# Two heads in each Gram product of a fused attention and recurrence block, other slots, and preparations in another order

## The chip, the cores and the metric

The kernel runs on one core of one Trainium2 chip. The metric is the device time of one launch in microseconds. Engines are called TensorE (PE; its weight loads PEld), VectorE (DVE), ScalarE (ACT), GpSimd (POOL) and SyncE (SP), which issues the DMAs.

## The reference, cut to what matters

Eight images of 96 channels and 64x64 pixels in float32 go through two residual blocks. Only the first of them touches the change:

```python
x = x + mdta(_gn(x))        # channel attention, 4 heads of d = 24 channels
x = x + rwkv(_gn(x))        # two-directional recurrence over 4096 pixels

def mdta_forward(x, ...):
    qkv = dwconv3x3(conv1x1(x, w_qkv), w_qkv_dw)
    q, k, v = jnp.split(qkv, 3, axis=1)
    q = l2norm(q.reshape(b, HEADS, d, hw))
    k = l2norm(k.reshape(b, HEADS, d, hw))
    attn = jax.nn.softmax(jnp.einsum('bhds,bhes->bhde', q, k) * temperature, axis=-1)
    out = conv1x1(jnp.einsum('bhde,bhes->bhds', attn, v).reshape(b, c, h, w), w_proj)
    kvf = dwconv3x3(conv1x1(out, w_kv), w_kv_dw)
    ...
    return conv1x1(jnp.einsum('bhde,bhes->bhds', attn, vf)..., w_projf)
```

A head needs the products of its own 24 query rows with its own 24 key rows, and the squares of each row for the two norms.

## The kernel before, in words

**Slots.** Images are worked in a software pipeline. One pass of `step` takes image b0 through the attention block while b1 and b2, the images before it, are in the recurrence, and bn, the next one, is loaded and normalised. A pass has 60 slots (`PERIOD`). Each engine's program is written out slot by slot, in order, from tables of slot numbers: `UNIT_SLOT`, `ATT`, `GN1`, `STATS_SLOT`, `LOAD_SLOT`, `SPLIT_SLOT` and `BESIDE` (for a pair of chunks of the recurrence, its `pairs` slot and how many slots later each operation stands). No scheduler moves anything: an engine does its slots in order, and semaphores make it wait.

**Convolution stage, slots 0 to 32.** In each slot `qk_chunk` makes 128 positions of q and k, 192 columns, by 21 half-precision products on TensorE (L643). ScalarE's `evacuate_qk` (L886) copies them into `qkT`. One slot later `gram_chunk` multiplies them in float32 into the PSUM bank `GRAM`: q against q and k (96x192, L690), and k against k (96x96, L691). The trace shows each of these float32 products as two instructions. In the order of TensorE a slot is: the convolution of chunk i, then (at four slots) a unit of v (`v_unit`), then the Gram product of chunk i-1, then projections of the recurrence. There are three banks for chunks and units, two of them where a group norm holds the third.

**Stage behind it, slots 33 to 59.** TensorE makes v's other chunks (`v_chunk`) and the output of the attention block (`out_chunk`); between them `attention` runs a chain over the engines: VectorE takes the diagonals of the Gram products (`norms`), GpSimd raises them to -1/2, TensorE spreads the key norms over the partitions (L722), VectorE makes the logits (L1189 to L1198), ScalarE the exponentials (L892), VectorE the attention matrix `bd` (L1201, L1203), TensorE the factors (L725, L726) and, after another trip through VectorE, the matrices and their largest entry (L730, L734). VectorE does the scans and most products of the recurrence all the while (a scan of 512 columns, x2, takes 2.46 us).

**Start.** x's first image is loaded. VectorE takes its statistics, scales it, and prepares the weights: GpSimd's `partition_all_reduce` gives the largest entries over the partitions (L1032); VectorE multiplies the 1x1 and the 3x3 weights into `comp` (96x2592, L1431), and splits them into a half-precision part and a rest, `wq_a` and `wq_b` (L1433, L1434). ScalarE and VectorE split x in four batches (`split_x`: two ACTIVATEs, then a subtraction on VectorE, L1168), and SP copies the parts into the other partitions (`put_x`, six DMAs a batch; `pack` and `pack_v` do it for the weights). TensorE and ScalarE begin image 0 only when all this has been signalled (`su_dve` at `SETUP_DVE`, L1445). GpSimd clears x's images, and v's images behind its power step (L1037, L1057).

Of the kernel before, what the change touches and what calls it, by code (L numbers as in the profile page):

```python
# [37 lines left out]
D = C // HEADS  # L38
TAPS = 9
# [11 lines left out]
PARAMS = (("ident", C), ("gavg", C), ("center", C), ("chan_avg", C), ("head_mask", C), ("wpfT", C), ("kvrT", 3 * C),  # L51
          ("dw2", TAPS), ("dwv", TAPS), ("tempc", 1), ("lng", 1), ("lnb", 1), ("wdec", 1), ("uc", 1))
# [32 lines left out]
UNIT_SLOT = [6, 7, 20, 21]  # L85
# [4 lines left out]
BESIDE = {'pairs': [9, 17, 24, 31, 36, 44, 51, 60], 'max': 0, 'diff': 1, 'exp': 2, 'scan': 4, 'weigh': 5, 'sums': 6, 'den': 6, 'num': 7, 'y': 8, 'r': 8, 'sigmoid': 9, 'gate': 11, 'centre': 12, 'square': 12, 'var': 13, 'rstd': 14, 'norm': 15, 'wo': 16, 'last': 17}  # L90
# [29 lines left out]
ATT = {'norms': 34, 'logits': 35, 'softmax': 36, 'factors': 36, 'taps': 37, 'matrices': 38, 'largest': 39, 'split': 40}  # L120
GN2 = dict(stats=0, mean=1, spread=2, var=3, scale=4, bias=5, copied=6, r=20)
GN1 = {'stats': 20, 'mean': 23, 'spread': 24, 'var': 25, 'scale': 26}
STREAM = 2
STATS_SLOT = [3, 4, 12, 16]
LOAD_SLOT = [0, 1, 5, 8, 14, 18, 48, 51]
KEEP_SLOT = 22
SPLIT_SLOT = [45, 48, 51, 54]
# [74 lines left out]
def build(nc, x, params, setup_params, dw_qkv, pix_mask_in, out):  # L202
    ctx = ExitStack()
    with ctx:
# [11 lines left out]
        ident, gavg, center, chan_avg, head_mask, wpfT, kvrT, dw2, dwv, tempc, lng, lnb, wdec, uc = (  # L216
# [15 lines left out]
        dws, rinv = sb("dws", [C, TAPS]), sb("rinv", [C, 2])  # L232
# [10 lines left out]
        logits, bd, m1 = sb("logits", [C, C]), sb("bd", [C, C]), sb("m1", [C, C])  # L243
        expd, rk_diag, rk_row = logits, bd, m1
# [22 lines left out]
        GRAM, SMALL = bank[2], bank[3]  # L267
# [40 lines left out]
        nn_max, amax_sb = sem("amax_step"), sem("amax_copied")  # L308
# [135 lines left out]

        def asrows(t):
# [3 lines left out]
        N_CONST = 3  # L449
        SETUP_DVE = 17  # L450
# [5 lines left out]
        def _(sp):  # L456
# [40 lines left out]
            def pack_v():  # L497
                sp.dma_start(wv_a[C:128, :], wv_a[0:THIRD, :]).then_inc(w_put, 16)
                sp.dma_start(wv_b[C:128, :], wv_a[THIRD:2 * THIRD, :]).then_inc(w_put, 16)
                sp.dma_start(wv_c[0:THIRD, :], wv_a[2 * THIRD:C, :]).then_inc(w_put, 16)  # L500
# [4 lines left out]
            sp.dma_start(setup, setup_params).then_inc(const_in, 16)  # L505
# [67 lines left out]

            put_x(FIRST[0], 0)
            sp.wait_ge(su_dve, 14)
            pack(wq_a, wq_b, wq_c, w_put)
# [17 lines left out]
        def _(pe):  # L594
# [69 lines left out]
            def v_unit(b, u, b1, bn):  # L664

                r0, r1 = band_rows(u)
# [19 lines left out]
            def gram_chunk(b, i):  # L686
# [3 lines left out]
                pe.matmul(GRAM[0:C, 0:QK], r[:, 0:C], r[:, 0:QK], start=(i == 0), stop=False)  # L690
# [28 lines left out]
            def attention(b, slot):  # L719
                if slot == ATT["logits"]:  # L720
                    pe.wait_ge(dk_ready, b + 1)
                    pe.matmul(SMALL[0:C, 0:C], ones[0:C, 0:C], rk_diag[:], start=True, stop=True).then_inc(rk_ps, 1)  # L722
# [776 lines left out]
```

## Time and profile before

| | |
|---|---|
| median of three runs | 1899.61 us (1893.59 to 1899.66) |
| profiled execution, its own time | 1893.84 us |
| span of the profiled execution, first to last instruction | 1891.9 us |
| TensorE busy in the span | 1561.0 us (83%) |
| VectorE busy | 1502.8 us (79%) |
| ScalarE busy | 996.3 us (53%) |
| GpSimd busy | 38.5 us (2%) |
| mean granted TensorE clock | 0.933 of full speed |

The span is that of one execution seen by the profiler; 1.9 us of the execution's own time lie outside it. Busy shares are averages over the start, eight images and the end, and say little of a single stage.

### The profile page before, as it was taken

To read this page: it belongs to the slowest core of one execution; us is meant where nothing else is said; L and a number is where in the kernel's file an instruction comes from. 1 tells how busy PE (TensorE), PEld (TensorE's weight loads), DVE (VectorE), ACT (ScalarE), POOL (GpSimd) and SP (SyncE) were. 2 spreads that over 40 slices of the span, in tenths; PEclk is the share of its full clock that TensorE was granted. 3 is DMA by queue.
4 is the path that set the end of the run, shared out by engine and by line. 5 is a ranking of instruction groups with operands and counts; after the bars stand their busy time and mean duration, and the time that the engine had idled before them with its cause. 6 is when DMAs were issued, how large, how long until landed. Compare 5 with 4: busy or idle time off the path is not lost. (4 is left out here: it accounts for less than half of the span.)

```text
span 1891.9 us, 26388 instructions
## 1 busy us (share of the span) xinstructions
PE 1561.0 (83%) x9860; PEld 1034.0 (55%) x9860; DVE 1502.8 (79%) x2073; ACT 996.3 (53%) x1205; POOL 38.5 (2%) x37
## 2 busy tenths in 40 slices
PE   0799988998988998988988898898989898886135
PEld 0795775466744775456744676456754576432011
DVE  5424488997889788887889878898789778898896
ACT  1222254665546654655547565565547565456465
POOL 5000000000000000000000000000000000000000
PEclk9999999999999999899999999899999999886557
DMA  3303210220212120220212120130212111100001
GB/s 79 87 26 84 54 51 21 60 73 10 68 40 79 42 69 21 60 66 18 68 35 65 54 64 22 52 85 17 68 30 63 29 28 41 32 17 17 0 0 33
DMA packets 41073, 86.45 MB, mean 46 GB/s; under 512 B 11856, under 2 KB 18800, under 8 KB 38640
## 3 DMA queue, kind: packets, MB, share of 16 engines
q1 hardware_dynamic: 40944, 84.73, 16.5%
q8 instruction: 81, 1.33, 0.3%
q14 instruction: 48, 0.39, 0.1%
HBM read 36.19 MB, written 12.58 MB: 26 GB/s over the span
## 5 line engine op out<-in xcount | busy, mean ns | idle before, releaser
L643 PE MATMUL banks<-wq_a,x_a 128*128 128x192 f16 (+1 forms) x2376 | 415.7, 247 | 52.4 <-DVE cols L1445 29.9
L643 PE MATMUL banks<-wq_b,x_b 128*128 128x192 f16 (+1 forms) x2376 | 415.2, 246 | 0.0
L886 ACT ACTIVATE qkT<-banks,pix_mask 128x192 f32<-128x192 f32 (+1 forms) x264 | 109.3, 417 | 438.0 <-PE banks L643 437.9
L643 PEld LDWEIGHTS banks<-wq_a,x_a 128*128 128x128 f16 (+1 forms) x2376 | 235.8, 99 | 86.3 <-issue 48.1
L643 PEld LDWEIGHTS banks<-wq_b,x_b 128*128 128x128 f16 (+1 forms) x2376 | 234.1, 99 | 32.9 <-issue 32.8
L1326 DVE TENSOR_TENSOR_SCAN q_run<-ax,q_run,bx 96x512 f32<-96x512 f32 x128 | 157.2, 1268 | 100.6 <-ACT ax L987 98.3
L643 PE MATMUL banks<-v_a,a_a 128*96 128x512 f16 x576 | 224.4, 390 | 0.1
L643 PE MATMUL banks<-v_b,a_b 128*96 128x512 f16 x576 | 223.0, 387 | 0.0
L635 PE MATMUL banks<-xs,kvr_scaled 96*96 96x512 f32 x256 | 128.5, 629 | 47.6 <-ACT kv L876 40.9
L1157 DVE SCALAR_TENSOR_TENSOR v_acc<-xn_m,dws,v_acc 96x378 f32<-96x378 f32 (+3 forms) x256 | 140.2, 593 | 27.4 <-ACT v_acc L914 26.9
L1362 DVE TENSOR_TENSOR_SCAN o_run<-cols,o_run,kv 96x512 f32<-96x512 f32 x128 | 157.2, 1268 | 2.3
L1342 DVE TENSOR_TENSOR_SCAN p_run<-ax,p_run,bx 96x512 f32<-96x512 f32 x128 | 156.6, 1264 | 0.0
L765 PE MATMUL banks<-hbuf,par 96*96 96x512 f32 x128 | 81.7, 773 | 88.1 <-DVE hbuf L1295 87.9
L643 PE MATMUL banks<-x_a,wq_a 128*96 128x512 f16 x360 | 150.3, 417 | 3.2 <-DVE low L1247 3.2
L981 ACT ACTIVATE bx<-dk,cols 96x1024 f32<-96x1024 f32 x64 | 73.3, 1146 | 144.6 <-DVE p_run L1348 86.1
L643 PE MATMUL banks<-x_b,wq_b 128*96 128x512 f16 x360 | 149.4, 415 | 0.0
L690 PE MATMUL banks<-qkT 128*96 128x192 f32 x528 | 131.9, 331 | 5.5 <-ACT qkT L886 5.5
L973 ACT ACTIVATE rden<-q_run 96x1024 f32<-96x1024 f32 x64 | 67.4, 1053 | 111.7 <-DVE q_run L1334 111.7
L643 PEld LDWEIGHTS banks<-v_a,a_a 128*96 128x96 f16 x576 | 72.0, 125 | 69.2 <-issue 19.9
L643 PE MATMUL banks<-wq_c,x_c 96*128 96x192 f16 (+1 forms) x792 | 109.4, 246 | 0.0
L643 PEld LDWEIGHTS banks<-v_b,a_b 128*96 128x96 f16 x576 | 72.2, 125 | 67.5 <-issue 17.9
L635 PEld LDWEIGHTS banks<-xs,kvr_scaled 96*96 96x96 f32 x256 | 38.9, 170 | 95.5 <-ACT kv L876 46.9
(179 smaller groups left out, 2766.6 us busy)
## 6 DMA issues: line engine op xcount, KB each, us to landing
xst<-x SPq DMA_DIRECT2D x56, 384.0 KB, 3.7
xs<-x SPq DMA_DIRECT2D x15, 768.0 KB, 7.4
x_b<-x_a SPq DMA_DIRECT2D x32, 195.0 KB, 2.5
x_c<-low SPq DMA_DIRECT2D x96, 65.0 KB, 2.0
out<-xs SPq DMA_DIRECT2D x8, 768.0 KB, 4.3
out<-xs SPq DMA_DIRECT2D x14, 384.0 KB, 4.0
v_b<-v_a SPq DMA_DIRECT2D x16, 195.0 KB, 2.5
v_c<-low SPq DMA_DIRECT2D x48, 65.0 KB, 2.1
```

The lines of the kernel that those rows point to most:

```text
L635: pe.matmul(side(proj_of(times, which), d), kvr_scaled[:, which * C:(which + 1) * C], xslot(b, chunk_of(j, d)), start=True, stop=True).the ...
L643: mm = pe.matmul(dst, stationary, moving, start=(i == 0), stop=(i == n - 1))
L690: pe.matmul(GRAM[0:C, 0:QK], r[:, 0:C], r[:, 0:QK], start=(i == 0), stop=False)
L765: pe.matmul(bank[6 + d][0:C, :], center, hbuf[:, d * CHUNK:(d + 1) * CHUNK], start=True, stop=True).then_inc(hc_done, 1)
L886: act.activation(qkT[0:m, i % QRING, :], QBANK[RING_BANK["q", i]][0:m, 0:QK], ACT.Copy, scale=pix_mask[0:m, i:i + 1]).then_inc(qk_evac, 1)
L973: act.activation(halves(rden[:]), before_t(q_run), ACT.Ln).then_inc(ln_den, 1)
L981: act.activation(bx[:], dk[:], ACT.Relu, bias=rw, scale=-1.0)
L1157: dve.scalar_tensor_tensor(out=acc, in0=src, scalar=dws[:, t:t + 1], in1=acc, op0=ALU.mult, op1=ALU.add).then_inc(taps_done[u % 2], 1)
L1326: dve.tensor_tensor_scan(after_t(q_run, d), direction(ax, d), direction(bx, d), start(q_run, d), ALU.mult, ALU.add).then_inc(q_ready, 1)
L1342: dve.tensor_tensor_scan(after_t(p_run, d), direction(ax, d), direction(bx, d), start(p_run, d), ALU.mult, ALU.add).then_inc(p_ready, 1)
L1362: dve.tensor_tensor_scan(after_t(o_run, d), rw.to_broadcast([C, CHUNK]), kslice(b, 0, j, d), start(o_run, d), ALU.add, ALU.max).then_inc(o ...
```

## The change

**Gram products by two heads.** The rows of the 1x1 and 3x3 weights are ordered on the host so that the 192 columns of a chunk stand as two groups: the queries and keys of heads 0 and 1, and those of heads 2 and 3 (`GROUPS` = 2). `gram_chunk` makes two 96x96 products, each group against itself, where it made a 96x192 and a 96x96 one. In each product the wanted query-key blocks stand beside others, which nothing reads, and the diagonal holds the norms of queries and keys. The steps behind it follow: `norms` is one product and one sum over both groups; logits, exponentials and the attention matrix are made in two halves of 48 columns; the factors take four products in place of two.

**Other slots.** v's units move from slots 6, 7, 20, 21 to 4, 5, 18, 19; the second and fourth pair of the recurrence from 17 and 31 to 18 and 30; `den` and `num` of each pair a slot earlier; the logits from 35 to 36, the factors from 36 to 37; the first group norm of the next image a slot later, with some loads.

**Preparations.** The maxima over the partitions are found by TensorE (a product of `ones` with a diagonal matrix, then a maximum along the row on VectorE) and no more by GpSimd. `comp`, `wq_a` and `wq_b` stand ahead of all splits of x but the first; SP packs them ahead of x's first batch. TensorE waits for them (`LOW_DVE`) and for x's first batch alone, and ScalarE's image 0 begins behind its four splits of x. GpSimd clears v's images when `su_dve` reaches `LOW_DVE`. `ones` stands in for the matrix of 1/96 in the variance, whose factor 1/96 moves into ScalarE's Ln.

```diff
-UNIT_SLOT = [6, 7, 20, 21]
+UNIT_SLOT = [4, 5, 18, 19]
...
-ATT = {'norms': 34, 'logits': 35, 'softmax': 36, 'factors': 36, 'taps': 37, 'matrices': 38, 'largest': 39, 'split': 40}
+ATT = {'norms': 34, 'logits': 36, 'softmax': 36, 'factors': 37, 'taps': 37, 'matrices': 38, 'largest': 39, 'split': 40}
...
+            sp.wait_ge(su_dve, CAST_DVE)
+            pack(wq_a, wq_b, wq_c, w_put)
             put_x(FIRST[0], 0)
-            sp.wait_ge(su_dve, 14)
-            pack(wq_a, wq_b, wq_c, w_put)
+            sp.wait_ge(su_dve, V_DVE)
             pack_v()
...
-                pe.matmul(GRAM[0:C, 0:QK], r[:, 0:C], r[:, 0:QK], start=(i == 0), stop=False)
-                pe.matmul(GRAM[0:C, QK:QK + C], r[:, C:QK], r[:, C:QK], start=False, stop=(i == NQ - 1)).then_inc(gram, 1)
+                for g in range(GROUPS):
+                    mm = pe.matmul(group(GRAM[0:C, :], g, C), group(r, g, C), group(r, g, C), start=(i == 0 and g == 0),
+                                   stop=(i == NQ - 1 and g == GROUPS - 1))
+                mm.then_inc(gram, 1)
...
-            pe.wait_ge(su_dve, SETUP_DVE)
-            pe.wait_ge(w_put, 128)
...
+            pe.wait_ge(su_dve, LOW_DVE)
+            pe.wait_ge(w_put, 80)
             step(FIRST[0], None, None, FIRST[1])
...
-                    act.activation(expd[:], logits[:], ACT.Exp, bias=att[:, 6:7], accum_out=att[:, 7:8]).then_inc(ex_ready, 1)
+                    for g in range(GROUPS):
+                        ex = group(logits, g, GCOLS)
+                        e = act.activation(ex, ex, ACT.Exp, bias=att[:, 6 + g:7 + g], accum_out=att[:, 2 + g:3 + g])
+                    e.then_inc(ex_ready, 1)
...
+            act.wait_ge(su_dve, TAPS_DVE)
+            step(FIRST[0], None, None, FIRST[1])
             act.wait_ge(su_dve, SETUP_DVE)
-            step(FIRST[0], None, None, FIRST[1])
...
-            pool.wait_ge(su_dve, 2)
-            pool.partition_all_reduce(cols[:, 1:3], cols[:, 8:10], C, RMAX).then_inc(su_pool, 1)
...
-            pool.wait_ge(su_pool, 2)
+            pool.wait_ge(su_pool, 1)
             rstd(0, FIRST[0])
+            pool.wait_ge(su_dve, LOW_DVE)
             for im in (v_a, v_b, v_c):
```

**TensorE, a Gram product of the first image.** Before, the last products of a chunk (`wq_c`), the two Gram products and the next chunk's first product:

```order
L643 MATMUL banks<-wq_b,x_b 128x192
L643 MATMUL banks<-wq_c,x_c 128x192 x3
L690 MATMUL banks<-qkT 96x192 [waits qk_evac]
L691 MATMUL banks<-qkT 96x96
L643 MATMUL banks<-wq_a,x_a 128x192 [waits qk_evac,x_put0]
```

With the change the same place reads so (L659 is the convolution's line, L710 the Gram product's):

```order
L659 MATMUL banks<-wq_b,x_b 128x192
L659 MATMUL banks<-wq_c,x_c 128x192 x3
L710 MATMUL banks<-qkT 96x96 [waits qk_evac]
L710 MATMUL banks<-qkT 96x96
L659 MATMUL banks<-wq_a,x_a 128x192 [waits qk_evac,x_put0]
```

Both products of the Gram step now have 96 columns; nothing else stands between the chunks.

**VectorE, the preparations.** Before, from the inverse scales (`rinv`) and v's weights (`wv`) to the splits of x (`low`):

```order
L1424 RECIPROCAL rinv<-cols 96x2
L1425 TENSOR_SCALAR kv<-kv,rinv 96x96 [waits setup_dve]
L1426 MEMSET wv_c 96x48 [waits setup_dve]
L1427 CAST wv_a<-kv 96x96
L1428 TENSOR_TENSOR wv_b<-kv,wv_a 96x96 [waits setup_dve]
L1429 TENSOR_SCALAR dws<-par,rinv 96x9
L1431 SCALAR_TENSOR_TENSOR kv<-kv,cols 96x2592 [waits setup_dve]
L1433 CAST wq_a<-kv 96x2592 [waits setup_dve]
L1434 TENSOR_TENSOR wq_b<-kv,wq_a 96x2592 [waits setup_dve]
L1168 TENSOR_TENSOR low<-xn_m,x_a 96x16x64 [waits x_hi_ready,xn_ready,setup_dve]
L1168 TENSOR_TENSOR low<-xn_m,x_a 96x16x64 [waits x_put0,x_hi_ready,xn_ready]
```

With the change (L1468 is `comp`, L1472 and L1474 `wq_a` and `wq_b`, L1478 the scaled weights of v, L1202 a split of x):

```order
L1468 SCALAR_TENSOR_TENSOR kv<-kv,cols 96x2592 [waits const_in,setup_dve]
L1472 CAST wq_a<-kv 96x2592 [waits composed]
L1202 TENSOR_TENSOR low<-xn_m,x_a 96x16x64 [waits x_hi_ready,xn_ready,setup_dve]
L1474 TENSOR_TENSOR wq_b<-kv,wq_a 96x2592
L1475 TENSOR_SCALAR cols<-cols 96x1 [waits setup_dve]
L1476 TENSOR_SCALAR cols<-cols 96x1 [waits setup_dve]
L1477 RECIPROCAL rinv<-cols 96x2 [waits setup_dve]
L1478 TENSOR_SCALAR kv<-kv,rinv 96x96 [waits setup_dve]
L1479 CAST wv_a<-kv 96x96 [waits setup_dve]
L1480 TENSOR_TENSOR wv_b<-kv,wv_a 96x96 [waits setup_dve]
L1481 TENSOR_SCALAR par<-par,rinv 96x9 [waits setup_dve]
L1202 TENSOR_TENSOR low<-xn_m,x_a 96x16x64 [waits x_hi_ready,xn_ready,setup_dve]
```

The large products and the first split moved ahead of v's weights; the other three splits of x stay behind v's weights (two more follow the last row).

**ScalarE, early slots of a late image.** Before, slots 5 to 7, from the reciprocal root of a variance (`sq`) on, with the chunks' evacuations (`qkT`), v's units (`xn_m`, `v_acc`), the denominators (`rden`) and the keys (`kv`):

```order
L944 ACTIVATE sq<-banks,cols 96x1024 [waits var_done]
L946 ACTIVATE sq<-sq 96x1024 [waits ln_var]
L886 ACTIVATE qkT<-banks,pix_mask 128x192 [waits gram,qk_conv]
L913 ACTIVATE xn_m<-banks 96x448 [waits v_split,x_split,v_point]
L914 ACTIVATE v_acc<-banks,dws 96x384
L973 ACTIVATE rden<-q_run 96x1024 [waits y_ready,den_ready]
L975 ACTIVATE rden<-rden 96x1024 [waits ln_den]
L886 ACTIVATE qkT<-banks,pix_mask 128x192 [waits gram,qk_conv]
L913 ACTIVATE xn_m<-banks 96x512 [waits v_split,x_split,v_point]
L914 ACTIVATE v_acc<-banks,dws 96x384
L876 ACTIVATE kv<-banks,kvr_bias 96x2x512 [waits kv_proj,ev_ready,bias_copied]
```

With the change, from slot 4 to slot 7:

```order
L917 ACTIVATE qkT<-banks,pix_mask 128x192 [waits gram,qk_conv]
L947 ACTIVATE xn_m<-banks 96x448 [waits v_split,x_split,v_point]
L948 ACTIVATE v_acc<-banks,par 96x384
L917 ACTIVATE qkT<-banks,pix_mask 128x192 [waits gram,qk_conv]
L947 ACTIVATE xn_m<-banks 96x512 [waits v_split,x_split,v_point]
L948 ACTIVATE v_acc<-banks,par 96x384
L978 ACTIVATE sq<-banks,cols 96x1024 [waits var_done]
L980 ACTIVATE sq<-sq 96x1024 [waits ln_var]
L1007 ACTIVATE rden<-q_run 96x1024 [waits y_ready,den_ready]
L1009 ACTIVATE rden<-rden 96x1024 [waits ln_den]
L917 ACTIVATE qkT<-banks,pix_mask 128x192 [waits gram,qk_conv] x2
L907 ACTIVATE kv<-banks,kvr_bias 96x2x512 [waits kv_proj,ev_ready,bias_copied]
```

The second unit, the root and the denominators now stand behind one evacuation (slot 5), and the evacuations of slots 6 and 7 follow them without other work between.

## Rows read from the trace of the kernel before

**Rows 1.** Windows: span; busy us (count) of PE, PEld, DVE, ACT, POOL; clock; DMA.

```profile
63.70:136.50 72.80, 72.80 (x798) 71.50 (x796) 23.86 (x53) 18.66 (x43) 0.55 (x1) 1.00 0.14 40
...
838.70:950.00 111.30, 101.62 (x868) 81.64 (x866) 88.86 (x130) 63.21 (x88) 1.09 (x2) 1.00 0.18 47
950.00:1052.10 102.10, 88.62 (x368) 46.06 (x368) 92.42 (x125) 60.18 (x63) 0.70 (x1) 0.95 0.21 56
```

**Rows 2.** What TensorE waited for in image 4, its convolution stage, 838.7 to 950.

```profile
PE banks L635 <- ACT kv L876: 4.7, 4, 1.7
PE banks L643 <- DVE gn L1099: 1.3, 1, 1.3
PE banks L643 <- ACT qkT L886: 1.3, 1, 1.3
```

**Rows 3.** What TensorE waited for in the stage behind it, 950 to 1052.1.

```profile
PE banks L734 <- DVE bd L1219: 2.9, 1, 2.9
PE banks L725 <- DVE bd L1203: 2.8, 1, 2.8
```

**Rows 4.** Timeline of all engines at the start: start, us, engine, line.

```profile
26.71 0.59 POOL L1037 TENSOR_TENSOR gn<-gn,cols 96x1 f32<-96x1 f32 x1 [6.80 <-issue]
27.27 3.67 POOL L1057 MEMSET v_a<- 128x4294 f16 x1
27.34 0.15 DVE L1097 TENSOR_SCALAR gn<-gn 96x1 f32<-96x1 f32 x1 [10.47 <-POOL gn L1037]
...
27.66 10.54 DVE L1416 TENSOR_SCALAR cols<-cols 96x2 f32<-96x2 f32 x1
...
34.50 3.67 POOL L1057 MEMSET v_c<- 96x4294 f16 x1
...
40.54 1.24 ACT L865 ACTIVATE xn_m<-xs,gn 96x1024 f32<-96x1024 f32 x1 [10.33 <-DVE low L1168]
40.61 0.27 DVE L1425 TENSOR_SCALAR kv<-kv,rinv 96x96 f32<-96x96 f32 x1
...
41.59 2.92 DVE L1431 SCALAR_TENSOR_TENSOR kv<-kv,cols 96x2592 f32<-96x2592 f32 x1
...
44.54 1.50 DVE L1433 CAST wq_a<-kv 96x2592 f16<-96x2592 f32 x1
...
46.08 2.85 DVE L1434 TENSOR_TENSOR wq_b<-kv,wq_a 96x2592 f16<-96x2592 f32 x1
...
47.26 1.97 SPq L495 DMA_DIRECT2D wq_c<-wq_a  x3
...
56.48 1.22 DVE L1168 TENSOR_TENSOR low<-xn_m,x_a 96x1024 f16<-96x1024 f32 x1 [2.57 <-DMA x_c<-low]
...
58.54 0.34 PE L643 MATMUL banks<-wq_a,x_a 128*128 128x192 f16 x1 [29.89 <-DVE cols L1445]
...
61.87 0.34 PE L643 MATMUL banks<-wq_a,x_a 128*128 128x192 f16 x1
...
62.17 0.42 ACT L886 ACTIVATE qkT<-banks,pix_mask 128x192 f32<-128x192 f32 x1 [5.86 <-PE banks L643]
...
63.70 0.49 PE L690 MATMUL banks<-qkT 128*96 128x192 f32 x2
```

**Rows 5.** Timeline of TensorE, one Gram product and the next chunk.

```profile
705.07 0.49 PE L690 MATMUL banks<-qkT 128*96 128x192 f32 x2
705.40 0.33 PE L691 MATMUL banks<-qkT 128*96 128x96 f32 x2
705.56 0.25 PE L643 MATMUL banks<-wq_a,x_a 128*128 128x192 f16 x1
```

**Rows 6.** Timeline of the weight loads (PEld), one Gram product.

```profile
702.89 0.33 PEld L691 LDWEIGHTS banks<-qkT 128*96 128x96 f32 x2
```

**Rows 7.** What VectorE waited for, 950 to 1052.1.

```profile
DVE m L1189 <- PE banks L722: 2.4, 1, 2.4
```

**Rows 8.** The exponentials on ScalarE: ns shortest/median/longest, first and last start.

```profile
L892 ACT ACTIVATE logits<-logits,att x8: 374/374/375, 145.7 to 1604.1; 96x96 f32<-96x96 f32 x8
```

More of the change, by code:

```diff
@@ L38 @@
 D = C // HEADS
+GROUPS = 2
+GCOLS = C // GROUPS
 TAPS = 9
@@ L664, in v_unit @@
             def v_unit(b, u, b1, bn):
+                if u == 0 and not before(b):
+                    pe.wait_ge(su_dve, TAPS_DVE)
+                    pe.wait_ge(wv_put, 48)
                 r0, r1 = band_rows(u)
@@ L720, in attention @@
                 if slot == ATT["logits"]:
+                    if not before(b):
+                        pe.wait_ge(su_dve, SETUP_DVE)
                     pe.wait_ge(dk_ready, b + 1)
-                    pe.matmul(SMALL[0:C, 0:C], ones[0:C, 0:C], rk_diag[:], start=True, stop=True).then_inc(rk_ps, 1)
+                    pe.matmul(SMALL[0:C, 0:C], ones[0:C, 0:C], diag, start=True, stop=True).then_inc(rk_ps, 1)
                 if slot == ATT["factors"]:
                     pe.wait_ge(bd_ready, b + 1)
-                    pe.matmul(SMALL[0:C, 0:C], wkpT[:], bd[:], start=True, stop=True)
-                    pe.matmul(SMALL[0:C, C:QK], bd[:], wpfT, start=True, stop=True).then_inc(m_ps, 1)
+                    for g in range(GROUPS):
+                        pe.matmul(SMALL[0:C, g * GCOLS:(g + 1) * GCOLS], group(wkpT, g, C), attn_of(g), start=True, stop=True)
+                    for g in range(GROUPS):
+                        mm = pe.matmul(SMALL[0:C, C:QK], group(attn, g, C), group(wpfT, g, C), start=(g == 0),
+                                       stop=(g == GROUPS - 1))
+                    mm.then_inc(m_ps, 1)
                 if slot == ATT["matrices"]:
@@ L1190, in attention @@
                     dve.wait_ge(rk_sb, b + 1)
-                    dve.scalar_tensor_tensor(out=logits[:], in0=GRAM[0:C, C:QK], scalar=att[:, 8:9], in1=rk_row[:],
-                                             op0=ALU.mult, op1=ALU.mult).then_inc(lg_step, 1)
+                    dve.wait_ge(rs_ready, 2 * b + 1)
+                    for g in range(GROUPS):
+                        lg = dve.scalar_tensor_tensor(out=by_head(group(logits, g, GCOLS)), in0=keys_of(group(GRAM[0:C, :], g, C)),
+                                                      scalar=att[:, 8 + g:9 + g], in1=by_head(group(rk_row, g, GCOLS)),
+                                                      op0=ALU.mult, op1=ALU.mult)
+                    lg.then_inc(lg_step, 1)
                     dve.wait_ge(lg_step, 3 * b + 1)
```

183 lines of the change are left out of this document (107 added, 76 removed).

## The prediction

> **What bounds the kernel now.** The busy shares of the whole span (TensorE 83%, VectorE 79%) name no bound, so I read them by stretch, then the waits of each stretch, then the timeline of the start. Of image 0's convolution stage TensorE is busy 72.80 of 72.80 us: there only its own work counts. In the same stage of image 4, where two older images are in the recurrence, it is busy 101.62 of 111.30 us and VectorE 88.86; in the stage behind it VectorE is busy 92.42 of 102.10 us and TensorE 88.62 [rows 1]. So the convolution stage goes at TensorE's pace, and the stage behind it closer to VectorE's. TensorE's idle time in the first is a set of short waits of 1.0 to 1.7 us for ScalarE's evacuations or a bank [rows 2]; in the second it waits 2.8 us for the attention matrix and 2.9 us for the largest entry, both from VectorE [rows 3]. At the start neither engine works for long: VectorE stands 10.47 us for GpSimd's power step, then one tensor_scalar of two columns takes 10.54 us, and TensorE's first convolution comes at 58.54 us, after 29.89 us of waiting [rows 4].
>
> **Gram products.** The four instructions of a chunk's two products start at 705.07 and the next chunk starts at 705.56, so they take 0.49 us; the pair of 192 columns takes 705.40 - 705.07 = 0.33 of it and the pair of 96 columns 705.56 - 705.40 = 0.16 [rows 5]. Four instructions of 96 columns should take 2 x 0.16 = 0.33 us, 0.165 us less per chunk. The weight loads do not forbid it: the two for 96 columns end within 0.33 us, overlap each other and the products before them, and the pair of 96 columns still took 0.16 us [rows 6]. With 33 chunks and 8 images that is 264 x 0.165 = 43.5 us of TensorE time, 5.4 us an image.
>
> How much of it reaches the end? All of it in image 0, whose stage has no idle time. In images 1 to 7 a chunk gives nothing where TensorE waits anyway. The waits for the keys' evacuation (`kv`, four in image 4) are such: ScalarE first evacuates the next chunk, then the keys, and the Gram product lies inside that wait; a shorter product makes the wait longer. With the bank waits that makes some 8 of 33 chunks: 6 in [rows 2] and two more of the same length for projections that follow a ScalarE step. I count 25 x 0.165 = 4.1 us an image for seven images, 29 us, and 5.4 us for image 0: **34 us**. The lower bound is 5.4 us for image 0 and 1 us for each other image, 12 us, if ScalarE and VectorE fill the room; the upper one is 43.5 us.
>
> **Attention chain and slots.** Here VectorE is the closer bound. It now stands 2.4 us for the product that spreads the norms [rows 7]. In the new order the fourth pair's scan, a slot earlier, stands between norms and logits and fills that time. Against it: logits and softmax now follow each other in one slot, so VectorE waits for two exponentials, where a scan lay between them before. One of 96 columns took 0.37 us of ScalarE [rows 8], and each has its sum read and handed over behind it, so I take two as 1 to 1.5 us. The extra half-size steps of the logits and of the matrix, and the steps that the norms save, I set against each other. TensorE's 2.8 us wait [rows 3] stays, for the norms product and the factors are still one slot apart. Moving v's units and `den` to earlier slots changes what stands before which evacuation on ScalarE, which has idle time there; I count nothing. So for this stage I take 0, between a gain of 2.4 us and a loss of 1.5 us an image in seven images: -17 to +10 us.
>
> **Start.** The terms follow VectorE's order. It stood from 27.34 - 10.47 = 16.87 us for the power step, because GpSimd had the all-reduce ahead of it; the power itself takes 0.59 us [rows 4]. Without the all-reduce the scale is known at about 17.9 us, 10 us earlier. TensorE's product for the maxima takes its place: two products of 96 columns, made while VectorE waits for the power, and five VectorE steps of 0.15 to 0.3 us: 19.1 us. Then `comp` 2.92, `wq_a` 1.50, a split of x 1.22, `wq_b` 2.85 [rows 4]: `LOW_DVE` at 27.6 us. Another 1.7 us may be won because VectorE no longer waits for the last constants ahead of the variance.
>
> Here the change meets its own clearing of v's images. The three memsets took from 27.27 to 34.50 + 3.67 = 38.17 us, 10.9 us, and the tensor_scalar of two columns that began at 27.66 ended at 38.20, with the last of them; one of 96 columns, after them, took 0.27 us [rows 4]. I read the first as held. The Trainium skill has the rule: on the page SBUF — State Buffer, section Who interferes with whom, a VectorE operation that uses both port pairs and a GpSimd operation exclude each other for a whole instruction, and tensor_scalar and casts are among those that can. The trace agrees with it, in the 10.54 us row. By it the memsets, started at `LOW_DVE`, would catch the next such operation, as they would by the row; the sum below is the same by both.
>
> That operation is v's scaled weights, a tensor_scalar of 96 columns (0.27 us alone), four short steps behind `wq_b`. Of the same kind as the row that was held, it starts after the memsets, so I let it end with them, at 27.7 + 10.9 = 38.6 us. Behind it on VectorE stand v's other weights (0.9 us) and the second split of x, to 40.8 us. Each later batch needs two ACTIVATEs (1.24 us each) and a split, about 3.75 us; ScalarE ends its fourth pair at 40.8 + 3.75 + 2.5 = 47.1 us, and only then comes to image 0's first evacuation (0.42 us) [rows 4]. TensorE can start chunk 0 when x's first batch has landed: SP's three `wq_c` issues took 1.97 us [rows 4], so eleven issues from 23.5 us on end at 30.7 us, and the landing leaves time for chunks 0 and 1 (5.2 us before) ahead of ScalarE, for which TensorE then waits. The first Gram product, at 63.70 us before [rows 4], comes at 47.5 us, 16.2 us earlier. TensorE has then been idle for some 9 us. Before, its first chunk took 61.87 - 58.54 = 3.33 us and the second 1.83 [rows 4]; I charge 1.5 us for a second slow chunk: **15 us** of gain at the start, and image 0 is TensorE's own, so it stays. Bounds: 9 us if VectorE, which ends its preparations at about 49 in place of 58.5 us, decides; 27 us if nothing is held.
>
> **Sum.** 15 + 34 + 0 = 49 us. 1893.8 us, the profiled execution's time, less 49 is **1845 us**. The median of the runs shown is 5.8 us above that execution, so a median may lie as much higher.
>
> **Rivals.** *Clearing holds nobody.* If v's weights run beside the memsets, splits and evacuations come 10 us earlier: 1835 us. For it: a tensor_scalar of one column took 0.15 us at 27.34, just after the first memset began [rows 4]. Against it: the held row was of the same operation with more columns. Chance 0.10.
>
> *The Gram gain is absorbed.* VectorE's 88.86 busy us of 111.30 leave it 22 us of room in the convolution stage, which speaks against; for it speaks that much of its idle time is a handshake with ScalarE, which a faster TensorE doesn't shorten. Then 12 us in place of 34: 1893.8 - 15 - 12 = 1867 us. Chance 0.17.
>
> *Hardly any change.* The start gives 9 us by its lower bound, the Gram products little, and the attention stage takes it back: 1889 us, within 0.5%, which is about what a measurement of this kernel can tell from no change. Chance 0.06.
>
> *Slower: ScalarE's queue in slot 5.* There v's second unit, the root of a variance and the denominators, whose wait for VectorE comes a slot earlier, stand behind one another; queued behind them are the evacuations of chunks 6 and 7, and TensorE's Gram product waits for the first. I expect a wait of about 1 us for TensorE there, as [rows 2] shows in other places today. But if `den` holds ScalarE for a whole slot, 2.2 us as a chunk with its Gram product takes, at each of five pairs in the convolution stage, that is 11 us an image and 77 us in seven: 1893.8 - 49 + 77 = 1922 us. It decides from 49/7 = 7 us an image. Against it: in image 4's convolution stage ScalarE waits for TensorE almost alone, so the values are there when it comes. Chance 0.07.
>
> **How the numbers follow.** My forecast has 0.60. With the first two rivals, faster by over 0.5% has 0.60 + 0.10 + 0.17 = 0.87, the same 0.06, slower 0.07. The range: below, the unheld start with a little of the attention stage's gain, 1820 us; above, the absorbed case with the 5.8 us of the median, 1873 us. It leaves out the last two rivals and the far ends of the bounds.
>
> **What would show it.** The first Gram product of image 0 near 47 us; a tensor_scalar or cast of v's weights of some 10 us beside the memsets (right), or of 0.3 us (wrong); Gram products of 0.33 us a chunk, and each of image 0's chunks shorter by 0.16 us; convolution stages of the middle images some 4 us shorter, their waits for `kv` some 0.16 us longer; stages behind them about as long as now. The prediction is wrong if waits of TensorE for `qkT` appear in slots 5 to 8, or if a middle image is no shorter than today.

## The result and the profile after

Four runs of the changed kernel have a median of 1851.23 us (1850.29 to 1852.52), four of the kernel before beside them 1896.69 us: a ratio of 0.9761, 95% interval 0.9738 to 0.9784. The profiled execution took 1850.29 us with a span of 1848.2, against 1893.84 and 1891.9. Forecast: 1845 us.

The stretches that answer to [rows 1] are image 0's convolution stage, image 4's, and the stage behind that. Columns: start and end, length, then busy time and instructions of TensorE, weight load, VectorE, ScalarE and GpSimd, then the granted clock of TensorE.

```profile
45.50:115.10 69.60, 69.60 (x796) 68.12 (x796) 25.57 (x61) 18.38 (x43) 0.55 (x1) 0.98 0.19 53
809.90:918.00 108.10, 98.18 (x868) 78.34 (x866) 89.59 (x130) 63.39 (x88) 1.09 (x2) 0.98 0.18 49
918.00:1021.00 103.00, 90.10 (x372) 47.01 (x373) 95.13 (x129) 60.85 (x65) 0.69 (x1) 0.93 0.21 55
```

The two convolution stages are 3.2 us shorter each, the stage behind is 0.9 us longer; and in a convolution stage the clock, 1.00 before, is now 0.98. The experiments come back to this small column.

The start, timeline of all engines, answers to [rows 4]:

```profile
15.35 0.55 POOL L1070 TENSOR_TENSOR gn<-gn,cols 96x1 f32<-96x1 f32 x1 [1.90 <-DVE gn L1129]
...
17.45 2.91 DVE L1468 SCALAR_TENSOR_TENSOR kv<-kv,cols 96x2592 f32<-96x2592 f32 x1
...
25.99 3.68 POOL L1091 MEMSET v_a<- 128x4294 f16 x1 [10.09 <-DVE wq_b L1474]
...
26.59 10.37 DVE L1478 TENSOR_SCALAR kv<-kv,rinv 96x96 f32<-96x96 f32 x1
...
33.22 3.67 POOL L1091 MEMSET v_c<- 96x4294 f16 x1
36.99 0.20 DVE L1479 CAST wv_a<-kv 96x96 f16<-96x96 f32 x1
...
45.04 0.71 ACT L917 ACTIVATE qkT<-banks,pix_mask 128x192 f32<-128x192 f32 x2
45.49 0.95 PE L710 MATMUL banks<-qkT 128*96 128x96 f32 x4 [9.02 <-ACT qkT L917]
...
49.28 0.50 PE L710 MATMUL banks<-qkT 128*96 128x96 f32 x4
```

The power step runs at 15.35 us instead of 26.71; v's scaled weights, a tensor_scalar, take 10.37 us and end at 36.96, with the third memset (33.22 + 3.67 = 36.89); the first Gram product starts at 45.49, 18.2 us earlier, and the next chunk comes 3.79 us later (normally 2.07): 1.7 us for a second slow start.

What TensorE waited for in image 4's convolution stage (us in total, times, longest), beside [rows 2]:

```profile
PE banks L651 <- ACT kv L907: 4.5, 4, 1.2
PE banks L619 <- DVE gn L1123: 3.6, 1, 3.6
PE banks L804 <- ACT kv L907: 1.2, 1, 1.2
PE banks L710 <- ACT qkT L917: 0.5, 1, 0.5
```

The 3.6 us wait for the first group norm stands where [rows 2] had one of 1.3 us for a later step of it. In the stage behind, beside [rows 3]:

```profile
PE banks L749 <- DVE attn L1244: 3.8, 1, 3.8
PE banks L757 <- DVE xn_m L1251: 2.5, 1, 2.5
PE banks L659 <- DVE xs L1299: 2.4, 1, 2.4
```

VectorE's 2.4 us wait for the norms [rows 7] is gone from this stage; TensorE's wait for the attention matrix went from 2.8 to 3.8.

Where the span's 43.7 us came from, by the first and last Gram product of each image: the first one 18.2 earlier; image 0's convolution stage 3.2 shorter; the seven others together 747.0 instead of 772.3, 25.3 shorter; the stages behind, the last included, 3.0 longer.

### The profile page after: what moved, and what is told of

Same layout as the page of the kernel before. It is cut to its first block and busy times, and to the rows that moved or that the text cites. A ratio compares the mean times of both kernels' runs of the same rounds, so it can differ in the third digit from the quotient of the medians.

```text
span 1848.2 us, 26497 instructions
## 1 busy us (share of the span) xinstructions
PE 1536.4 (83%) x9898; PEld 1012.5 (55%) x9898; DVE 1511.5 (82%) x2085; ACT 997.9 (54%) x1221; POOL 38.1 (2%) x36
## 3 DMA queue, kind: packets, MB, share of 16 engines
q1 hardware_dynamic: 40944, 84.77, 16.8%
## 5 line engine op out<-in xcount | busy, mean ns | idle before, releaser
L659 PE MATMUL banks<-wq_a,x_a 128*128 128x192 f16 (+1 forms) x2376 | 425.7, 250 | 30.9 <-DMA x_c<-low 13.8
L659 PE MATMUL banks<-wq_b,x_b 128*128 128x192 f16 (+1 forms) x2376 | 425.6, 250 | 0.0
L659 PEld LDWEIGHTS banks<-wq_a,x_a 128*128 128x128 f16 (+1 forms) x2376 | 239.2, 101 | 62.7 <-issue 52.5
L659 PEld LDWEIGHTS banks<-wq_b,x_b 128*128 128x128 f16 (+1 forms) x2376 | 237.5, 100 | 31.6 <-issue 30.9
L659 PE MATMUL banks<-v_a,a_a 128*96 128x512 f16 x576 | 223.5, 388 | 0.1
L659 PE MATMUL banks<-v_b,a_b 128*96 128x512 f16 x576 | 222.4, 386 | 0.0
L651 PE MATMUL banks<-xs,kvr_scaled 96*96 96x512 f32 x256 | 132.7, 647 | 38.4 <-ACT kv L907 37.8
L659 PE MATMUL banks<-x_a,wq_a 128*96 128x512 f16 x360 | 147.5, 410 | 6.0 <-DVE low L1289 5.9
L710 PE MATMUL banks<-qkT 128*96 128x96 f32 (+1 forms) x1056 | 137.3, 253 | 17.1 <-ACT qkT L917 17.1
L659 PE MATMUL banks<-x_b,wq_b 128*96 128x512 f16 x360 | 146.1, 406 | 0.0
L1191 DVE SCALAR_TENSOR_TENSOR v_acc<-xn_m,par,v_acc 96x378 f32<-96x378 f32 (+3 forms) x256 | 140.9, 594 | 4.5 <-ACT v_acc L948 4.4
L792 PE MATMUL banks<-hbuf,par 96*96 96x512 f32 x128 | 75.3, 718 | 80.5 <-DVE hbuf L1337 80.5
L710 PEld LDWEIGHTS banks<-qkT 128*96 128x96 f32 (+1 forms) x1056 | 114.8, 167 | 27.5 <-ACT qkT L917 21.7
L659 PE MATMUL banks<-wq_c,x_c 96*128 96x192 f16 (+1 forms) x792 | 111.6, 250 | 0.0
L659 PEld LDWEIGHTS banks<-v_a,a_a 128*96 128x96 f16 x576 | 71.8, 125 | 68.5 <-issue 18.7
L659 PEld LDWEIGHTS banks<-v_b,a_b 128*96 128x96 f16 x576 | 71.9, 125 | 66.7 <-issue 16.8
```

The costliest lines, as they stand in the source:

```text
L651: pe.matmul(side(proj_of(times, which), d), kvr_scaled[:, which * C:(which + 1) * C], xslot(b, chunk_of(j, d)), start=True, stop=True).the ...
L659: mm = pe.matmul(dst, stationary, moving, start=(i == 0), stop=(i == n - 1))
L710: mm = pe.matmul(group(GRAM[0:C, :], g, C), group(r, g, C), group(r, g, C), start=(i == 0 and g == 0), stop=(i == NQ - 1 and g == GROUPS - 1))
L792: pe.matmul(bank[6 + d][0:C, :], center, hbuf[:, d * CHUNK:(d + 1) * CHUNK], start=True, stop=True).then_inc(hc_done, 1)
L1191: dve.scalar_tensor_tensor(out=acc, in0=src, scalar=dws[:, t:t + 1], in1=acc, op0=ALU.mult, op1=ALU.add).then_inc(taps_done[u % 2], 1)
```

## The experiments

Ratios are to runs of the kernel before, made beside each; they were on more than one chip. Sums over stages or places are from the one profiled execution of each kernel.

### The start: what holds v's weights

`e3_clear_behind_weights` lets GpSimd clear v's images seven VectorE steps later.

```
-            pool.wait_ge(su_dve, LOW_DVE)
+            pool.wait_ge(su_dve, TAPS_DVE)
             for im in (v_a, v_b, v_c):
```

> The changed kernel with GpSimd's clearing of v's images started seven VectorE steps later, behind v's weights. Theory: the tensor_scalar of 10.4 us falls to 0.3, the first Gram product of image 0 comes at about 35 us in place of 45.5, without a second slow chunk, and as image 0 is TensorE's alone all of it stays: 1839 to 1842 us. Rival: the start is bounded by SP's copies of x, or the clearing holds a later step just as long: 1848 to 1852 us.

`e5_two_inputs` leaves the memsets where they are and computes the same three weights with another operation, whose factor is a second input.

```
-link(dve.tensor_scalar(wv32, wqT[:, QK:], rinv[:, 0:1], WSCALE, ALU.mult, ALU.mult))
+link(dve.scalar_tensor_tensor(out=wv32, in0=wqT[:, QK:], scalar=WSCALE,
+     in1=rinv[:, 0:1].to_broadcast([C, C]), op0=ALU.mult, op1=ALU.mult))
 (likewise wv_a and dws)
```

> The changed kernel with the clearing where it is, but v's three weight steps (a tensor_scalar of 96 columns, a cast, a tensor_scalar of 9) made as operations with two tensor inputs, the second a broadcast column. Theory: what GpSimd's memsets hold is the kind of operation, so these run beside them in 0.2 to 0.4 us, and the time is that of the run with the later clearing, 1839 to 1843 us. Rival: memsets hold any VectorE operation of many columns: a step of 10 us again and 1849 to 1853 us.

Measured: 1839.11 us (0.9717, 0.9703 to 0.9730) and 1839.94 us (0.9723, 0.9708 to 0.9737), 12 and 11 us under the changed kernel. Timeline of the first:

```profile
26.28 0.27 DVE L1478 TENSOR_SCALAR kv<-kv,rinv 96x96 f32<-96x96 f32 x1
...
27.40 3.68 POOL L1091 MEMSET v_a<- 128x4294 f16 x1 [11.81 <-DVE par L1481]
```

and of the second:

```profile
25.68 3.68 POOL L1091 MEMSET v_a<- 128x4294 f16 x1 [10.09 <-DVE wq_b L1474]
...
26.28 0.25 DVE L1478 SCALAR_TENSOR_TENSOR kv<-kv,rinv 96x96 f32<-96x96 f32 x1
```

Ahead of the memsets the tensor_scalar takes 0.27 us; beside the memset, the other operation takes 0.25. The first Gram product of image 0 starts at 35.5 and 35.6 us instead of 45.5, without the second slow chunk. So the memsets hold this kind of operation, not VectorE, and the hold cost the changed kernel 11 to 12 us. The Trainium skill has this on the page SBUF — State Buffer, section Who interferes with whom: an operation with two inputs in SBUF meets a GpSimd operation that reads there, not one that only writes. The 0.25 us row, beside a memset, agrees. A tensor_scalar of one column was not held: in the changed kernel one that started at 26.15 us, beside the first memset, took 0.21 us. `e3_clear_behind_weights` is the fastest kernel of the study.

### Gram products and slot tables: two by two

`e1_wide_gram` gives the two Gram products 144 columns each, 288 in all as before; 48 of each are read by nothing.

```
-  mm = pe.matmul(group(GRAM[0:C, :], g, C), group(r, g, C), group(r, g, C), ...
+  mm = pe.matmul(GRAM[0:C, 144*g:144*g + 144], group(r, g, C), r[:, 48*g:48*g + 144], ...
```

> The changed kernel (1851 us) with the Gram products as wide as before: two of 144 columns, 288 in all as 192 + 96 were; slots and preparations stay as changed, and the result is the same. Theory: the narrow products give 0.165 us in all chunks but those in which TensorE waits for the keys' evacuation, so this run is 30 to 36 us slower than the changed kernel, 1881 to 1887 us, and the waits for the keys are 1.0 us each in place of 1.17. Rival, the gain is absorbed: 12 us slower, 1863 us. Rival, nothing is absorbed: 43 us slower, 1894 us.

`e2_old_slots` keeps the narrow products and puts back all seven tables:

```
-UNIT_SLOT = [4, 5, 18, 19]
+UNIT_SLOT = [6, 7, 20, 21]
...  (BESIDE, ATT, GN1, STATS_SLOT, LOAD_SLOT, SPLIT_SLOT likewise)
```

> The changed kernel with all seven slot tables as before (units, pairs and offsets, attention, group norm, loads, splits); Gram products and preparations as changed. Theory: the slots are worth little by themselves, 1846 to 1858 us, and the convolution stages of the middle images are as long as in the changed kernel to within 1 us. Rival, the new slots are what lets the shorter Gram product through: 1870 us or more. Rival, the new slots cost something, for TensorE now waits 3.6 us an image for the first group norm: 1832 to 1842 us.

`e12_preparations_alone` has both edits: wide products and old tables.

> The preparations of the changed kernel alone: Gram products of 144 columns each (288 in all, as before) and all seven slot tables as before. It is the fourth corner beside narrow Gram with new tables (1851.2 us), wide Gram with new tables (1877.0) and narrow Gram with old tables (1878.5). Theory, that the narrow Gram and the new tables are worth little apart and 27 us together: the start alone, 16 to 17 us, so 1878 to 1883 us. Rival, that each has its own gain and they add: 1877.0 + 1878.5 - 1851.2 = 1904 us, so that the preparations would be worth nothing by the end. A result between tells how much of each gain is its own.

| | old tables | new tables |
|---|---|---|
| wide products | 1884.22 us, 0.9938 (0.9924 to 0.9952) | 1876.95 us, 0.9908 (0.9893 to 0.9923) |
| narrow products | 1878.47 us, 0.9919 (0.9905 to 0.9933) | 1851.23 us, 0.9761 (0.9738 to 0.9784) |

All four have the new preparations. The narrow product is worth 5.8 us with the old tables and 25.7 with the new; the tables 7.3 us with the wide product and 27.2 with the narrow; both together 33.0. Added, they would be 13.1: 20 us belong to neither alone. The ratios, each good to some 3 to 4 us, say the same: 3.6 and 28 us for the narrow product. That refutes my theory for `e2_old_slots`, that the tables are worth little; `e1_wide_gram` and `e12_preparations_alone` missed their forecasts by 4 and 1 us.

By stages of the profiled executions (the sum of images 1 to 7's convolution stages, then of the stages behind images 0 to 6): wide and old 774.5 and 690.4; wide and new 757.7 and 702.7; narrow and old 774.1 and 688.4; narrow and new 747.0 and 690.0. With the old tables seven convolution stages, each with 33 chunks shorter by 0.16 us, were 0.4 us shorter in all. Where did 0.16 x 33 = 5.3 us an image go? The stages also show that half of what belongs to neither edit alone lies behind the convolution stage: in the stages behind, where no Gram product stands, narrow products save 2.0 us with the old tables and 12.7 with the new.

Most of the joint gain lies in the middle images. From the first Gram product of image 2 to that of image 7, five images, it is 1082.5 us with wide products and old tables, 1078.6 with the new tables alone, 1083.6 with the narrow products alone, and 1063.3 with both. Neither edit alone moves these five periods by more than 4 us; what holds them in the first three kernels is not shown.

### Where the narrow product's gain went

Windows of single chunks, from one Gram product to the next, image 4, kernel before:

```profile
859.51:867.07 7.56, 5.90 (x34) 3.54 (x33) 1.53 (x2) 2.06 (x3) 0.00 (x0) 1.00 0.00 0
913.39:917.34 3.95, 3.95 (x31) 2.82 (x30) 3.86 (x5) 1.45 (x4) 0.00 (x0) 1.00 0.77 217
```

The same chunks (6 and 20) with narrow products and old tables, and chunk 19 ahead of the second:

```profile
842.71:851.97 9.26, 7.45 (x35) 3.87 (x33) 1.56 (x3) 2.06 (x3) 0.00 (x0) 0.82 0.01 2
893.21:898.40 5.19, 3.30 (x30) 2.60 (x29) 1.38 (x2) 5.19 (x8) 0.00 (x0) 0.93 0.64 180
898.40:903.50 5.10, 5.10 (x30) 3.32 (x29) 5.01 (x5) 1.21 (x3) 0.00 (x0) 0.74 0.75 222
```

The intervals with a shorter product are longer, by 1.70 and 1.15 us, and their granted clock is below 1.00: part of each ran at the lower of the clock's two levels (1.2 instead of 2.4 GHz). TensorE's timeline of chunk 6 shows what came first, before:

```profile
861.82 1.96 PE L635 MATMUL banks<-xs,kvr_scaled 96*96 96x512 f32 x4 [1.66 <-ACT kv L876]
863.62 1.88 PE L744 MATMUL banks<-sq,woG 96*96 96x512 f32 x4
```

and with narrow products and old tables:

```profile
845.02 2.36 PE L651 MATMUL banks<-xs,kvr_scaled 96*96 96x512 f32 x4 [1.81 <-ACT kv L907]
847.18 3.22 PE L771 MATMUL banks<-sq,woG 96*96 96x512 f32 x4
```

The wait for ScalarE is 0.15 us longer, as long as the product became shorter; behind it the same two projections take 2.36 and 3.22 us instead of 1.96 and 1.88. In this image the shorter product gave nothing at the wait, and then the clock took 1.7 us. But it does not take the longer wait. With wide products and old tables (`e12_preparations_alone`) image 4's chunk 6 is as long, behind the old wait of 1.66 us:

```profile
849.72 2.46 PE L651 MATMUL banks<-xs,kvr_scaled 96*96 96x512 f32 x4 [1.66 <-ACT kv L907]
851.98 3.11 PE L771 MATMUL banks<-sq,woG 96*96 96x512 f32 x4
```

```profile
847.41:856.67 9.26, 7.60 (x35) 3.95 (x33) 1.54 (x2) 2.06 (x3) 0.00 (x0) 0.82 0.01 2
```

Over images 1 to 7 the clock is below 1.00 in chunk 6 in one image of the kernel before (image 7), in three of `e12_preparations_alone` and in five of `e2_old_slots`, where images 6 and 7 took 7.56 us behind the same 1.81 us wait. So the longer wait goes with more such falls, and does not decide each.

Over these seven convolution stages, narrow instead of wide products changed (us):

| | old tables | new tables |
|---|---|---|
| chunk 6 | +3.4 | 0.0 |
| chunks 19 and 20 | +5.9 | -1.3 |
| chunks 25 to 27 | +3.6 | +11.7 |
| all other chunks | -13.3 | -21.1 |
| time at the lower clock level | 10.2 to 30.7 | 6.8 to 27.3 |

The first four rows add up to -0.4 and -10.7 us; the last is not part of the sum and grows by 20.5 us in both columns. As the lower level is half the speed, that costs at most 10 us, so the clock explains part of what the narrow products lose, and as much with either set of tables. It does not explain why they are worth 5.8 us with one and 25.7 with the other.

`e9_filler_at_two_waits` tests the clock's part by giving work back: in `e2_old_slots`, 6 of the 33 chunks are wide again, most of them ahead of these two waits.

```
+WIDE = (0, 5, 6, 17, 18, 19)
+  n = 144 if i in WIDE else C
```

> The kernel with all slot tables as before (1878.5 us), in which six of the 33 Gram chunks of an image (0, 5, 6, 17, 18, 19) are wide again: their 2 products have 144 columns instead of 96, and the 48 more are read by nothing. So it does more work, 6 x 0.165 = 1.0 us of TensorE's time an image, just ahead of the two waits of 1.81 and 1.89 us behind which the granted clock is 0.82 and 0.74. Theory, that what eats the narrow Gram's gain there is the clock, which falls once these waits grow by 0.15 to 0.6 us over what they were before (1.66 and 1.28): the clock stays at 1.00 there, the intervals of 9.26, 5.19 and 5.10 us come back to about 7.56, 4.4 and 4.0, 3.7 less 1.0 us an image, 1858 to 1868 us. Rival, that VectorE and ScalarE set these intervals and the clock follows: the useless columns only add, 1878 to 1886 us.

Measured: 1874.10 us (0.9878, 0.9857 to 0.9900), 4 us under `e2_old_slots` by the medians, 3 by the spans (1872.5 against 1875.7): a little faster with more work, but far from the 1858 to 1868 forecast. Timeline, chunk 6:

```profile
842.85 1.96 PE L652 MATMUL banks<-xs,kvr_scaled 96*96 96x512 f32 x4 [1.66 <-ACT kv L910]
844.65 1.88 PE L774 MATMUL banks<-sq,woG 96*96 96x512 f32 x4
```

Windows of chunks 6, 19, 20, and then 25 and 26:

```profile
840.54:848.10 7.56, 5.90 (x34) 3.46 (x33) 1.53 (x2) 2.06 (x3) 0.00 (x0) 1.00 0.01 2
889.64:894.16 4.52, 3.08 (x29) 2.58 (x28) 1.02 (x1) 4.52 (x7) 0.00 (x0) 1.00 0.69 189
894.16:897.96 3.80, 3.80 (x31) 2.66 (x29) 3.71 (x4) 1.45 (x4) 0.00 (x0) 1.00 0.77 215
909.61:914.77 5.16, 3.04 (x28) 2.83 (x26) 4.02 (x12) 4.96 (x6) 0.55 (x1) 0.84 0.00 0
914.77:917.68 2.91, 2.91 (x27) 2.85 (x26) 2.41 (x3) 0.77 (x2) 0.00 (x0) 0.70 0.00 0
```

In image 4 the theory held at the two places: 7.56 at full clock, as forecast, and 4.52 + 3.80 instead of 5.19 + 5.10 (4.4 + 4.0 forecast). But chunks 25 and 26, 3.65 + 2.34 us in `e2_old_slots`, now take 5.16 + 2.91: TensorE, earlier by the 3.7 us won, waits 2.1 us there instead of 1.4 for the first group norm's last step on VectorE, and the clock falls there instead. Over images 1 to 7 the two places (chunks 6, 19 and 20) win 12.2 us, the other four wide chunks cost 4.3 and chunks 25 to 27 cost 5.3; with 0.8 us won elsewhere, 3.5 us are left in the stages. Part of the miss is that the forecast took image 4 for all seven: in `e2_old_slots` the clock fell in chunk 6 in five images and in chunks 19 and 20 in two. So useless columns ahead of a wait can bring an interval back; that VectorE's queue decides how much of a gain the stage can keep is what this last wait suggests, not more.

### Single tables put back

Each is the changed kernel with one table of before: `e6_old_units` UNIT_SLOT [6, 7, 20, 21], `e7_old_beside` BESIDE (pairs 17 and 31, den 6, num 7), `e8_old_att` ATT (logits 35, factors 36), `e4_old_gn1` GN1 (20, 23, 24, 25, 26).

> The changed kernel with one table as before: v's units in slots 6, 7, 20, 21 again. Theory, that this table alone is what lets the narrow Gram products through: TensorE waits again 1.8 us for a kv bank behind Gram chunk 6 and 1.9 us for a bank of v's unit at 20, the granted clock falls to about 0.82 and 0.74 behind these two waits, the conv stage goes from 108.1 back to about 112 us, 1870 to 1880 us. Rival, that the tables for the pairs and the attention matter as much: a third of that or less, under 1860 us.

> The changed kernel (1851 us) with one table as before: the pairs of the stage behind at slots 17 and 31 instead of 18 and 30, den at 6 and num at 7 of a pair. The units' table alone cost 19 us when put back, the attention's 6, the group norm's 11. Theory, that each table was fitted to the others, so that any one put back costs some us an image: 1856 to 1870 us, with longer waits of TensorE or clocks under 1.00 in the conv stage. Rival, that the pairs' slots have no part in it: 1849 to 1853 us.

> The changed kernel with the attention's table as before (logits 35, factors 36). Theory, that the later attention slots are what lengthened the stage behind by some 1 us an image (102.1 to 103.0 for image 4): that stage goes back to about 102, 7 us in all, 1842 to 1846 us. Rival, that the stage behind grew because the conv stage leaves it more of VectorE's work: no change, 1848 to 1853 us. Other side: the earlier slots make TensorE wait for the diagonal matrix, 1855 us or more.

> The changed kernel with the first group norm's table back one slot (stats 20 to scale 26). In the changed kernel the profile of image 4 has a wait that before has not: TensorE 3.6 us for the group norm's variance, after which two chunks (894.34 to 905.78) run at granted clocks of 0.80 and 0.94. Theory, that the table's step to a later slot is what makes this wait: the two intervals of 7.40 and 4.04 us become about 3.7 and 2.3 as in the kernel with all tables old, up to 5 us an image in images 1 to 6, so 1820 to 1835 us. Rival, that VectorE is simply late there (7.29 us busy in the 7.40): its steps come a slot earlier and push others, the gain is under 0.5 us an image, 1846 to 1853 us.

| table of before | time, ratio | change in convolution stages 1 to 7, in stages behind 0 to 6 |
|---|---|---|
| units | 1870.01, 0.9861 (0.9840 to 0.9882) | +13.2, +6.3 |
| pairs, den, num | 1882.00, 0.9936 (0.9918 to 0.9955) | +14.4, +13.2 |
| attention | 1857.38, 0.9797 (0.9781 to 0.9814) | +1.4, +5.2 |
| group norm | 1862.58, 0.9823 (0.9806 to 0.9841) | +16.6, -2.0 |

Each of these tables makes the kernel slower when it alone is of before. They are worth some 67 us one by one (18.8 + 30.8 + 6.2 + 11.4 by the medians) and all seven 27, so they are not separate gains but one arrangement. The units' table met the low end of its theory (1870 to 1880) in time, but image 4's convolution stage went to 109.1 us, not 112. With the old one image 5's chunk 6 takes 9.26 us again, image 4's 7.56, both behind a wait of 1.81 us. The pairs' cost more than forecast. For attention and group norm I had the sign wrong. With the attention's old slots, image 4's stage behind shows

```profile
PE banks L749 <- DVE attn L1244: 7.7, 1, 7.7
```

in place of the 3.8 us above: the "other side" of that expectation. The group norm's later slots, which I blamed for the new 3.6 us wait, save more than the wait costs.

### The wait for the group norm

The new tables with wide products (`e1_wide_gram`) have this wait too, 2.7 us in image 4; the narrow products made it 3.6. VectorE is late there, and TensorE pays twice. VectorE's timeline in the changed kernel, then the windows of chunks 25 and 26:

```profile
896.84 1.22 DVE L1412 TENSOR_TENSOR dk<-kv,o_run 96x1024 f32<-96x1024 f32 x1
897.97 0.14 DVE L1121 TENSOR_TENSOR gn<-gn,banks 96x1 f32<-96x1 f32 x1
898.15 0.22 DVE L1123 SCALAR_TENSOR_TENSOR gn<-gn 96x1 f32<-96x1 f32 x1
```

```profile
894.34:901.74 7.40, 3.82 (x29) 3.51 (x28) 7.29 (x13) 4.08 (x5) 0.00 (x0) 0.80 0.00 0
901.74:905.78 4.04, 4.04 (x31) 2.91 (x30) 3.32 (x8) 1.77 (x3) 0.55 (x1) 0.94 0.00 0
```

Two more edits, both on top of `e3_clear_behind_weights`, make TensorE ask later.

```
-GN1 = {'stats': 21, 'mean': 24, 'spread': 25, 'var': 26, 'scale': 27}
+GN1 = {'stats': 21, 'mean': 24, 'spread': 25, 'var': 28, 'scale': 29}   (e10_var_later)
+GN1 = {'stats': 23, 'mean': 26, 'spread': 27, 'var': 28, 'scale': 29}   (e11_gn1_later)
```

> The kernel that clears v's images behind v's weights (1839 us), with the group norm's variance product two slots later (var 28, scale 29 instead of 26, 27) and its other steps unmoved. Theory, that the 3.6 us wait of TensorE for the group norm is VectorE's lateness at one place (its spread at 897.97 stands behind a pair's scans) and that TensorE pays for it twice, by the wait and by granted clocks of 0.80 and 0.94 behind it: the two intervals of 7.40 and 4.04 us become about 3.7 to 6 and 2 to 3.8, 2 to 5 us an image less in six or seven images, 1808 to 1828 us. Rival, that VectorE sets the stage's pace: TensorE then waits a little later for v's taps or the pairs, the sum stays, 1835 to 1843 us. Other side: the bank that the group norm holds for two slots longer takes one from the ring, and TensorE waits for a bank, 1845 us or more.

> As the kernel before in this call, but all steps of the first group norm two slots later (stats 23, mean 26, spread 27, var 28, scale 29). Theory: as there, 1808 to 1828 us; its spread moves too, so VectorE's queue has it behind more of the pair's work and the wait shrinks by less, 1815 to 1835. Rival, VectorE sets the pace: 1835 to 1843 us.

Measured: 1844.77 us (0.9738, 0.9703 to 0.9772) and 1848.67 us (0.9752, 0.9736 to 0.9768), where 1839.11 was to be beaten; all eight runs are slower than all five of `e3_clear_behind_weights`, and the theory fell. In the first, image 4, the waits and then chunks 26 and 27:

```profile
PE banks L710 <- ACT qkT L917: 3.7, 2, 3.2
```

```profile
893.42:900.56 7.14, 3.96 (x32) 2.60 (x30) 6.65 (x14) 5.48 (x7) 0.00 (x0) 0.92 0.00 0
900.56:908.93 8.37, 8.02 (x31) 5.32 (x32) 7.68 (x12) 1.25 (x2) 0.54 (x1) 0.50 0.00 1
```

The group norm's wait is gone and one of 3.2 us for ScalarE's evacuation has come, with a whole interval of 8.37 us at the lower level. Over images 1 to 7 chunk 25 became 30 us shorter and chunks 26 to 28 35 us longer, so the wait moved. In this stretch VectorE is busy 6.65 of 7.14 and 7.68 of 8.37 us; that it has little left to give there, and that the order only chooses where TensorE waits, fits these figures but is not tested further.

## Why the prediction was right, and where it was wrong

**Time and range**: 1851 against 1845, inside 1820 to 1873. The sum came near partly by luck: three of its steps failed (named below), and their errors largely cancel.

**Start, forecast 15 us.** The order of steps, the hold and its end with the memsets held: 36.96 us against 38.6, first Gram product at 45.5 against 47.5, a second slow chunk of 1.7 us against 1.5. `wq_b` ended 1.7 us earlier than the sum had it, as much as the prediction named as possible and left out. 18.2 - 1.7 = 16.5 us won by image 0. The price of the hold, put at 10 us, was 11 to 12. But "image 0 is TensorE's own, so it stays" failed as a step: with the preparations alone, image 1 starts 15.6 us earlier and image 7 only 8.9, and the run is 9.8 us faster. The convolution stages of images 1 to 7 became 2.2 us longer (chunk 6 alone 3.4, where the clock fell in three images instead of one) and the stages behind 4.3.

**Gram products, forecast 34 us.** 0.16 us a chunk: image 0's chunks went from 2.23 to 2.07. That a shorter product makes the waits for `kv` longer held too: with the new tables three of image 4's four at line L651 are 1.02 us with wide products and 1.17 with narrow ones. What failed is the step "25 of 33 chunks pass it on", put at 29 us for images 1 to 7 and made as if it did not depend on the tables. In their convolution stages the narrow products saved 0.4 us with the old tables and 10.7 with the new, as waits absorb much of the rest and a few chunks become longer. With the new tables their 29.0 us (by the spans) are 5.6 in image 0 (5.4 forecast), 10.7 there, and 12.7 in the stages behind, of which the prediction said nothing. "The Gram gain is absorbed", a rival at 0.17 and 12 us, is what happens with the old tables: 5.8 us.

**Attention chain and slots, forecast 0.** The scan fills VectorE's 2.4 us wait, as said, and the wait for two exponentials is 0.8 us, where 1 to 1.5 was forecast. But "I count nothing" for the units and `den` is the step that missed: the tables are worth 7 us with the wide product and 27 with the narrow one. With the wide product they shorten the convolution stages of images 1 to 7 by 16.8 us and lengthen the stages behind by 12.3. So the 25.3 us that these convolution stages won look like the Gram products' 29, but are 16.8 from the tables and 10.7 from the products, less the 2.2 above. That the stages behind are only 3.0 us longer in the end is as much a sum of opposites.

**Rivals.** Clearing that holds nobody: refuted by the 10.37 us row. ScalarE's queue in slot 5: no image has a wait of TensorE for `qkT` in slots 5 to 8; image 4's one, 0.5 us, is at chunk 10, where 0.2 us stood before. Not foreseen: the 3.6 us wait for the group norm.

**Open.** What holds the period of a middle image when only one of the two edits is made, and so why they are worth 20 us more together; why wide products with new tables lengthen the stages behind by 12 us (702.7 against 690.4); why the clock falls behind the same wait in one image and not in the next; which slots in the pairs' table carry its 31 us, pairs or `den` and `num`; what the loads' and splits' tables do.

## What to carry to other kernels

Read the granted clock by single intervals of the loop: where the work of an engine that paces a stage is made shorter next to a wait, the wait grows, and the clock behind it can take more than was saved. Count such falls over all images before pricing them: one image shows what a fall costs, not how often it comes. An edit of work and an edit of order can be worth little apart and much together, so price them in a two by two, not as a sum. Before moving a late step for the engine that waits, ask whether the engine that is waited for is full there; if it is, the wait only moves.

## What the runs showed of the hardware

Three memsets in a row held one tensor_scalar of 96 columns (0.27 us alone) for 10.37 us, through all three; a scalar_tensor_tensor of the same size ran in 0.25 us beside the first of them. A fall of TensorE's clock behind a wait cost 1.70 us in chunk 6 (9.26 instead of 7.56 us). Behind a wait of 1.66 us there it came in 4 of 21 images (the kernel before, `e12_preparations_alone` and `e9_filler_at_two_waits`, images 1 to 7), behind one of 1.81 us in 10 of 14 (`e2_old_slots`, `e6_old_units`), and behind one of 1.02 or 1.17 us in none (`e1_wide_gram`, the changed kernel). The Trainium skill, TensorE: Matmul & The Clock Gate, Part 1, says that the clock has two levels, and that how busy the engine has been of late chooses between them. The rows agree: means of 0.70 to 0.94 stand behind waits, and 0.50, the lower level throughout, in one interval.
